# Graph network kernel: the histogram's row of counts as fp32 in PSUM, and layer 2's message softmax with its reciprocal sums and one spread mask in PSUM

**Profile.** How to read it: one execution, slowest core, us unless ns; L and a number is a source line. 1 busy time by engine, 2 the same in 40 slices (tenths; PEclk the granted TensorE clock), 3 DMA queues, 4 the chain that set the end, 5 groups by cost and what they waited for, 6 DMA issues and landing times. The chain is left out here.

```text
span 10260.4 us, 49825 instructions
## 1 busy us (share of the span) xinstructions
PE 2033.9 (20%) x9240; PEld 913.5 (9%) x9240; DVE 5453.1 (53%) x10335; ACT 797.2 (8%) x1238; POOL 7449.3 (73%) x7519
## 2 busy tenths in 40 slices
PE   3300000000000000002000000000005777777773
PEld 2200000000000000002000000000004222222221
DVE  9803411112111111112566666668983999999994
ACT  0000000000000000000000000000442111111110
POOL 6877777776777777777777777774766777777774
PEclk9999999999999999996555555555555555555555
DMA  1341211111111111112333333332331111121111
GB/s 29 12 19 30 48 29 29 26 28 39 54 54 54 54 54 50 49 45 60 92 99 96 103 106 106 106 106 73 151 127 26 38 41 35 40 41 37 38 41 25
DMA packets 410121, 586.82 MB, mean 57 GB/s; under 512 B 224134, under 2 KB 344129, under 8 KB 389334
## 3 DMA queue, kind: packets, MB, share of 16 engines
q0 software_dynamic: 232160, 148.47, 10.4%
q1 hardware_dynamic: 118086, 354.04, 10.1%
q10 hardware_dynamic: 59824, 83.85, 3.2%
HBM read 348.70 MB, written 237.17 MB: 57 GB/s over the span
## 5 line engine op out<-in xcount | busy, mean ns | idle before, releaser
L554 POOL DMA_INDIRECT arena<-tab,arena x4992 | 4812.8, 964 | 1517.3 <-issue 1515.2
L554 POOL DMA_INDIRECT arena<-tab_src,arena x1664 | 1615.2, 971 | 502.3 <-issue 502.3
L937 PE MATMUL bank<-w_mlp,arena 64*128 64x256 f32 x3328 | 1019.3, 711 | 0.0
L1225 DVE TENSOR_TENSOR arena<-arena,bank 128x1664 f32<-128x1664 f32 x32 | 60.4, 1888 | 1774.2 <-DMA arena<-tab,arena 1774.2
L1253 DVE TENSOR_TENSOR_SCAN arena<-bank,arena 128x52 f32<-128x52 f32 x2048 | 482.6, 306 | 385.4 <-DMA arena<-fill 374.0
L867 PE MATMUL bank<-arena,from_left 128*128 128x32 f32 x6 | 1.9, 411 | 2829.2 <-DVE arena L986 2232.0
L1156 DVE TENSOR_TENSOR arena<-arena 128x52 f32 x32 | 8.0, 251 | 997.4 <-DMA arena<-tab,arena 994.7
L1453 DVE TENSOR_TENSOR arena<-bank,arena 128x256 f32<-128x256 f32 x1248 | 535.0, 482 | 0.0
L813 ACT ACTIVATE arena<-bank,w_mlp 64x256 f32<-64x256 f32 x832 | 389.7, 468 | 1790.9 <-PE bank L920 1780.4
L1461 DVE TENSOR_REDUCE arena<-arena 128x128 f32<-128x1024 f32 x416 | 502.0, 1207 | 0.0
L554 POOL DMA_INDIRECT fetched<-sums,node_idx_sb x392 | 379.2, 967 | 123.9 <-issue 118.2
(11 more groups left out here) (241 smaller groups left out, 4879.3 us busy)
## 6 DMA issues: line engine op xcount, KB each, us to landing
arena<-tab,arena POOLq DMA_INDIRECT x4992, 2.4
sums<-arena SPq DMA_DIRECT2D x96, 832.0 KB, 3.6
fill<-arena ACTq DMA_DIRECT2D x32, 1664.0 KB, 6.6
arena<-in_edge_attr SPq DMA_DIRECT2D x32, 1664.0 KB, 6.8
arena<-fill SPq DMA_DIRECT2D x32, 1664.0 KB, 7.9
message_logits<-arena SPq DMA_DIRECT2D x32, 1664.0 KB, 11.7
arena<-message_logits SPq DMA_DIRECT2D x32, 1664.0 KB, 7.5
sums<-arena ACTq DMA_DIRECT2D x32, 884.0 KB, 3.6
```

The source lines that it names most:

```text
L554: pool.indirect_dma_start(out=to, out_offset=None, in_=table, in_offset=bass.IndirectOffsetOnAxis(ap=idx, axis=0)).then_inc(done, 16)
L937: last = pe.matmul(to(half), l3_h[q][on, t * P:(t + 1) * P], w_mlp2[on, :], start=False, stop=True)
```

**Starting point.**

| what | value |
|---|---|
| time, median of 3 runs | 10280.2 us (10279.33 to 10282.04) |
| the profiled execution's own time, and its span | 10262.19 us, 10260.4 us |
| busy in the span: VectorE, GpSimd, TensorE, ScalarE | 53%, 73%, 20%, 8% |
| histogram on VectorE: L1068, L1070 | 128 x 1879 ns, 128 x 1473 ns (medians), from 49.5 us to 459 us |
| first gather of layer 0, first scatter of targets | 53.0 us, 800.2 us |
| node indices out through DRAM and back | 78.7 us and 2.7 us to land; the cursors beside them 102.6 us |
| one step of GpSimd's gathers of layer 0 | 944 ns busy (median) |
| layer 2's last loop: L1363, 32 scans | first at 7164.9 us, last at 7671.7 us, one every 16.57 us |
| in that loop on VectorE: L1352, L1360 | 0.80 us, 0.27 us each |
| in that loop on GpSimd: L669 | two in 5.93 us |
| in that loop on ScalarE: L782, L787, L791 | 2.96 us, 1.57 us, 3.64 us each |
| z load, sums store, from issue to landing | 7.5 us, 3.9 us (medians) |

**Task.**

```python
h = jnp.maximum(_layernorm(x, axis=-1), 0.0)
x = x + _L0_gnn_ref(h, L0_gnn_attn_w, src, dst)     # layers 0, 1 and 3: other message formulas
...
# layer 2, per edge, 2 heads of 32 features (HF = 64)
e = jnp.sum(leaky_relu(feat_src[src] + feat_dst[dst]) * attn, axis=-1, keepdims=True)
alpha = exp(e - segment_max(e, dst)[dst]) / denom[dst]
msg = jax.nn.softmax(en * r_feat * alpha, axis=-1)  # softmax over 32 features
g_agg = jax.ops.segment_sum(msg, dst, num_segments=n)
g_sum = jnp.sum(g_agg, axis=1)                      # over the two heads
rst = (feat + g_sum) @ W1 + b1
```

**Change tried.** The row of counts gets a third copy, in fp32 in PSUM (`iota_near`), and both comparisons of the histogram read that copy. The sums of layer 2's message softmax and their reciprocals (`l2_norm`) move from SBUF to PSUM. The spread mask (`l2_goes_on`), two buffers in SBUF before, becomes one buffer in PSUM; ScalarE writes the mask of block b + 1 after the scan of block b, ahead of the turned sums, and the first one before the loop. The four PSUM tensors become slices of one.

```diff
--- before.py
+++ after.py
@@ -247,8 +247,6 @@
         l2_z = [take(T * HF, T, HF) for _ in range(ZRING)]
         l2_msg = [take(T * F, F, T) for _ in range(2)]
         l2_scanned = [take(T * F, F, T) for _ in range(2)]
-        l2_goes_on = [take(T * F, F, T) for _ in range(2)]
-        l2_norm = [take(2 * T, T, 2) for _ in range(2)]
         l2_cont = take(C)
         at_sums = at[0]
         l2_sums = [take(T * F, T, F) for _ in range(2)]
@@ -280,7 +278,10 @@
         at[0] = arena_n - 3 * CHUNK * F
         chunk_x, chunk_h, chunk_sq = (take(CHUNK * F, CHUNK, F) for _ in range(3))
 
-        bank = [ctx.enter_context(nc.psum_tensor(f"bank{n}", [P, 2, 512], F32)) for n in range(4)]
+        psum = ctx.enter_context(nc.psum_tensor("psum", [P, 8, 512], F32))
+        bank = [psum[:, 2 * n:2 * n + 2, :] for n in range(4)]
+        l2_goes_on = flat(psum)[:, 2048:2048 + T * F].rearrange("p (f t) -> p f t", t=T)
+        l2_norm = [psum[:, 2 + n, 0:2 * T].rearrange("p (t h) -> p t h", h=2) for n in range(2)]
         l3_sh_near = [bank[1][:, n, 0:4 * T].rearrange("p (t c) -> p t c", c=4) for n in range(2)]
 
 
@@ -289,6 +290,8 @@
         l0_weight = bank[3][:, 1, T:2 * T]
         l2_attn_near = bank[2][:, 0, 0:HF]
         l2_top = bank[3][:, 1, 0:2 * T].rearrange("p (t h) -> p t h", h=2)
+
+        iota_near = bank[3][:, 0, 0:P]
 
         def layer_sems(n, single, double=""):
 
@@ -784,12 +787,16 @@
             def turn_sums(b, r, i):
 
                 q = r % 2
-                act.activation(l2_goes_on[q], bc(l2_cont[:, bass.ds(b * T, T)], [P, F, T], 1), ACT.Copy)\
-                   .then_inc(L2["goes_on_ready"], 1)
                 act.wait_ge(L2["msg_free"], b + 3)
+                if not isinstance(b, int) or b + 1 < NB:
+                    mask = l2_cont[:, bass.ds(b * T + T, T)]
+                    act.activation(l2_goes_on, bc(mask, [P, F, T], 1), ACT.Copy).then_inc(L2["goes_on_ready"], 1)
                 act.wait_ge(L2["stored"][q], i * (8 * ZRING) + r // 2 * 16)
                 act.activation(l2_sums[q], l2_scanned[q].rearrange("p f t -> p t f"), ACT.Copy).then_inc(L2["sums_ready"], 1)
 
+            act.wait_ge(L2["msg_free"], 2)
+            act.wait_ge(L2["others_ready"], 1)
+            act.activation(l2_goes_on, bc(l2_cont[:, 0:T], [P, F, T], 1), ACT.Copy).then_inc(L2["goes_on_ready"], 1)
             z_blocks(act.Fori, 2, exponentials, turn_sums)
             linear_act(LSTEPS, lambda i: act.wait_ge(L2["inputs_ready"], i + 1), lambda i: std(3, i))
             if stop == 3:
@@ -1026,6 +1033,7 @@
             v.wait_ge(S["iota_made"], 3)
             run(v.tensor_copy(iota_f[:, :], iota_i[:, :]))
             run(v.tensor_copy(iota_b[:, :], iota_i[:, :]))
+            run(v.tensor_copy(iota_near, iota_i[:, :]))
             v.tensor_copy(part_f[:, :], part_i[:, :]).then_inc(L0["rows_free"], RING)
             v.wait_ge(L0["rows_free"], RING)
             for to, op in ((ident, ALU.is_equal), (before, ALU.is_gt), (after, ALU.is_lt), (upto, ALU.is_ge)):
@@ -1066,9 +1074,9 @@
                     v.wait_ge(S[f"onehot_used{s}"], i + 1)
                     at_k = i * (2 * KB) + s * KB
                     v.tensor_tensor(onehot_lo[s], bc(dst_lo[:, bass.ds(at_k, KB)], [P, KB, P], 2),
-                                    bc(iota_b[:, :], [P, KB, P], 1), ALU.is_equal)
+                                    bc(iota_near, [P, KB, P], 1), ALU.is_equal)
                     v.tensor_tensor(onehot_hi[s], bc(dst_hi[:, bass.ds(at_k, KB)], [P, KB, J], 2),
-                                    bc(iota_b[:, 0:J], [P, KB, J], 1), ALU.is_equal).then_inc(S[f"onehot_made{s}"], 1)
+                                    bc(iota_near[:, 0:J], [P, KB, J], 1), ALU.is_equal).then_inc(S[f"onehot_made{s}"], 1)
             v.wait_ge(S["hist_done"], 1)
             v.tensor_copy(stat[:, 0, :], bank[0][:, 0, 0:J]).then_inc(S["cnt_ready"], 1)
             v.wait_ge(S["prefix_done"], 1)
@@ -1360,7 +1368,7 @@
                 run(v.scalar_tensor_tensor(l2_msg[q][:, :, 0], l2_scanned[1 - q][:, :, T - 1], cont[:, bass.ds(b * T, 1)],
                                            l2_msg[q][:, :, 0], ALU.mult, ALU.add))
                 v.wait_ge(L2["goes_on_ready"], b + 1)
-                v.tensor_tensor_scan(flat(l2_scanned[q]), flat(l2_goes_on[q]), flat(l2_msg[q]), 0.0, ALU.mult, ALU.add)\
+                v.tensor_tensor_scan(flat(l2_scanned[q]), flat(l2_goes_on), flat(l2_msg[q]), 0.0, ALU.mult, ALU.add)\
                  .then_inc(L2["msg_free"], 1)
 
             z_blocks(lambda start, stop: dve.loop(stop, 3 * ZRING), 1, normalise, scan_messages)
```

**Estimate beforehand.** GpSimd's gathers were taken to bound layer 0, VectorE layer 2's last loop, the engines delaying each other; 93 us from the histogram and about 108 us from the loop, together about 200 us, gave 10080 us, range 10030 to 10150.

**After the run.** The edit saved 2.4% of the run time.

The kernel after takes 10036.39 us (median of 4 runs, 10025.26 to 10038.76) against 10280.01 us before, a ratio of 0.9761 with a 95% interval of 0.9744 to 0.9777: 243.6 us less, where 200 us less was forecast.

A forecast was written before the change was run, and what follows sets the result against it.

The forecast's parts named there:

- VectorE's own time in the histogram stays: Layer 0's histogram: VectorE stays at about 430 us while about 251 gathers each gain 0.37 us, 93 us in all.
- The strongest case against a gain: Histogram: PSUM operands double the comparisons, first scatter slips some 200 us, kernel about 10370 us; slower was given 0.03.
- A block of the loop costs 13.2 us: Layer 2's last loop: a block falls from 16.57 to 13.2 us, 32 x 3.4, about 108 us saved.
- tighter z loads: Layer 2's last loop: z loads get tighter, part of taking 13.2 us per block instead of about 11.9 us.
- the exclusion: Histogram and loop: a VectorE instruction with two large SBUF operands seems to exclude GpSimd from SBUF, and the reverse.
- a flat wait: Layer 2's last loop: small update L1360 may wait half a scaling, part of 13.2 us instead of about 11.9 us.

The follow-up runs named there:

- the first experiments: Follow-up kernels, each an edit of the kernel before or after, run beside the kernel before, whose medians there were 10265.43, 10267.13 and 10266.4 us.

**Why the forecast held, and which of its terms missed.**

The main cause of the 243.6 us (10280.01 to 10036.39 us, ratio 0.9761, 95% interval 0.9744 to 0.9777) is that large VectorE instructions no longer take both inputs from SBUF: in the histogram VectorE no longer holds up GpSimd's gathers, and in layer 2's last loop the two engines no longer hold up each other. Single changes showed the size of each part: the histogram's row moved alone gave 94.4 us, putting the mask back into SBUF cost about 106 us, putting the softmax's sums and reciprocals back about 52 us; the sum, 252 us, agrees with the whole within the intervals. The forecast time, 10080 us, was 44 us too high, and the measured one lies only 6 us above the lower end of the forecast range (10030 to 10150 us); the four runs go down to 10025 us.

- *VectorE's own time in the histogram stays.* Right: 1.88 and 1.47 us for the two comparisons, before and after. The strongest case against a gain, PSUM operands twice as slow, did not happen.
- *A block of the loop costs 13.2 us.* This step missed: it takes 11.88 us, the bare sum of VectorE's instructions (11.9 us in the forecast). The 1.3 us on top were for tighter z loads (the loads of a block's logits into the ring of four buffers) and for the small update of the first column, which keeps its SBUF operands and was expected to wait for half a scaling on GpSimd. The update takes 0.28 us in the median, 0.36 us in the mean: the loop gained about 148 us where 108 us were forecast, and that term is nearly all of the 44 us between 200 and 243.6 us. That the update hardly waits is a near miss, and nothing in the forecast or the change arranged it. GpSimd's two scalings start when the z load lands; in the 27 blocks from the third on in which they run, that is 5.4 to 6.4 us before the update starts, and they take 5.94 us, so that they end between 0.42 us before and 0.54 us after its start. Six of these 27 updates take over 0.30 us, the longest 0.62 us; the one of the loop's first block takes 1.89 us. With 1.47 us of needless work ahead of each scaling, about every second update took 1.2 to 1.7 us, the mean rose to 0.88 us and the 32 scans took 18.3 us longer. The forecast knew the exclusion but gave each update a flat wait, when the order of the two engines fixes where it falls.
- *The tighter z loads may cost something.* They did not set the pace: with ScalarE turning the sums before it makes the mask, GpSimd's scalings, which wait for the load, came some 1.6 us earlier against VectorE's instructions, and a block still took 11.87 us, with GpSimd then waiting for VectorE.

Open: one of the four runs after took 10025 us, the other three 10035 to 10039 us, a wider spread than before (10279 to 10282 us). The scaling's thin margin is a possible reason, but the experiments do not show it, and 13 runs of the kernel before, made beside the first experiments, spread over 8 us themselves (10261.74 to 10269.42 us). The loop also begins 91.0 us earlier, not 95 us, in the profiled pair. Six kernels with the histogram's row in PSUM enter the loop between 7051.1 and 7057.5 us, and the two with it in SBUF at 7143.5 and 7147.4 us: a few us there come and go between executions, and what moves them stays open.

**What to carry to other kernels.**

Where an engine's instruction lasts about twice its own time, or a one-column instruction lasts microseconds, look on the timeline for the instruction of the other engine that ends at the same moment: VectorE and GpSimd were getting in each other's way here, and one operand in PSUM ended it at no cost to VectorE (comparison 1.88 us both ways, scan 6.99 to 3.62 us). Count the victim too: the engine that paid in the histogram was GpSimd with its gathers, while VectorE's times showed nothing. A remaining conflict is priced by where the order of the engines puts it, not by an average over the other engine's busy time.

**What the runs showed of the hardware beyond what was expected.**

Two bf16 inputs from SBUF brought VectorE no speed in these broadcast comparisons: 1.88 us for 1664 elements, against 1.89 us with fp32 in SBUF and 1.88 us with fp32 in PSUM as the second input. The exclusion follows from order: the later instruction waits for the earlier one's end, so it shows once as a slow VectorE (scan 6.99 us) and once as a slow GpSimd (its one-column tick 1.51 to 3.51 us, a gather 1.09 to 1.50 us). The one that waits need not be large: the tick has one column, and the small update of 32 elements took up to 3.00 us before the change, until GpSimd's scaling had ended. In the histogram it was one-sided: two gathers came per 3.20 us of comparisons, while the comparisons kept their 1.88 us.
